# Weight loads, router sums, gate products and down products of a transformer layer on 8 cores

**Profile.** One profiled execution on the slowest core, in us unless ns is written; L12 is line 12 of the kernel. 1 busy time (PEld: TensorE's weight loads), 2 busy tenths in 40 slices (PEclk: granted clock), 3 DMA queues, 4 the chain that ended last, 5 costly groups with the idle time before them and its releaser, 6 DMA issues.

```text
span 2707.2 us, 50456 instructions; the slowest of 8 cores (2662.3 to 2707.2 us)
## 1 busy us (share of the span) xinstructions
PE 2495.4 (92%) x18476; PEld 1374.1 (51%) x18476; DVE 1334.1 (49%) x2141; ACT 980.6 (36%) x1467; POOL 389.5 (14%) x256
## 2 busy tenths in 40 slices
PE   5899999998899999999898899889899999998799
PEld 3455544443344444457677677767544444443344
DVE  6522766666742122257787788778422321211233
ACT  3433544444221021137676677667311111112000
POOL 0000000000000000001000100000274656450111
PEclk8899999998999999999999999999999999999899
DMA  5636999994344341556775687351477877655765
GB/s 181 186 111 135 169 150 171 165 167 114 117 153 161 116 138 35 156 162 108 133 122 119 121 126 127 67 60 41 96 199 159 215 181 190 161 156 115 211 220 203
DMA packets 399235, 387.00 MB, mean 143 GB/s; under 512 B 234352, under 2 KB 328176, under 8 KB 398960
## 3 DMA queue, kind: packets, MB, share of 16 engines
q1 hardware_dynamic: 370256, 276.26, 46.0%
q0 software_dynamic: 28704, 106.97, 15.8%
HBM read 240.29 MB, written 116.39 MB: 132 GB/s over the span
## 4 chain that ended last, share of the span: by engine, by line
PE 61%; DVE 13%; DMA 10%; issue 7%; ACT 6%; SPq 1%; DVEq 0%; PEldq 0%; ACTq 0%; POOL 0%; POOLq 0%
PE psum L217 42%; PE psum L1490 13%; PE psum L1535 7%; DMA stag<-qrow 4%; DVE pl L225 2%; ACT p L245 2%; DVE t1b L225 2%; DVE oo L225 1%; DMA oT<-OD 1%; DMA wld<-wqkv 1%; SPq L608 1%; DVE osm L248 1%; DMA wld<-wsgu 1%; DMA hTm<-hro 1%; DVE ph L236 1%
## 5 line engine op out<-in xcount | busy, mean ns | idle before, releaser
L217 PE MATMUL psum<-wb,xnT 128*128 128x512 bf16 x2304 | 529.2, 389 | 15.3 <-DVE t2b L225 9.6
L217 PE MATMUL psum<-vt,ph 128*128 128x129 bf16 (+1 forms) x4352 | 412.9, 221 | 58.3 <-DVE pl L225 34.3
L217 PEld LDWEIGHTS psum<-vt,ph 128*128 128x128 bf16 x4352 | 347.0, 99 | 141.1 <-issue 111.6
L217 PE MATMUL psum<-vt,pl 128*128 128x129 bf16 x2176 | 395.9, 224 | 12.8 <-issue 12.8
L1490 PE MATMUL psum<-gub,xgT 128*128 128x512 bf16 x1728 | 380.5, 380 | 5.3 <-DVE mh L225 3.2
L217 PEld LDWEIGHTS psum<-wb,xnT 128*128 128x128 bf16 x2304 | 224.8, 100 | 285.7 <-issue 42.5
L225 DVE TENSOR_TENSOR pl<-p,ph 128x1024 bf16<-128x1024 f32 (+1 forms) x288 | 336.0, 1167 | 56.8 <-DVE ph L236 26.8
L217 PE MATMUL psum<-xnT,guw 128*128 128x512 bf16 x1536 | 336.4, 382 | 3.4 <-DVE hh L225 3.4
L245 ACT ACTIVATE p<-psum 128x1024 f32<-128x1024 f32 (+1 forms) x288 | 279.8, 972 | 115.6 <-PE psum L217 106.0
L1490 PEld LDWEIGHTS psum<-gub,xgT 128*128 128x128 bf16 x1728 | 169.4, 98 | 210.6 <-issue 8.1
L217 PEld LDWEIGHTS psum<-xnT,guw 128*128 128x128 bf16 x1536 | 151.3, 99 | 187.8 <-issue 9.5
(11 more groups left out here) (185 smaller groups left out, 2412.1 us busy)
## 6 DMA issues: line engine op xcount, KB each, us to landing
wx<-wexp POOLq DMA_DIRECT2D x42, 1024.0 KB, 6.8
xqb<-xrem POOLq DMA_DIRECT2D x56, 512.0 KB, 7.6
XG<-zer SPq DMA_DIRECT2D x39, 512.0 KB, 5.5
YD<-yb SPq DMA_DIRECT2D x39, 512.0 KB, 3.4
wld<-wsgu SPq DMA_DIRECT2D x32, 512.0 KB, 4.6
wld<-wqkv SPq DMA_DIRECT2D x24, 512.0 KB, 7.3
xr<-xloc SPq DMA_DIRECT2D x16, 512.0 KB, 5.1
XN<-xrow SPq DMA_DIRECT2D x16, 512.0 KB, 2.8
```

The lines of the kernel that those rows point to most:

```text
L217: return PE.do(lambda e: e.matmul(o, lhsT, rhs, start=start, stop=stop, skip_group_check=skip), *toks, sig=sig)
```

**Starting point.**

| what | before |
|---|---|
| time, median of 3 (lowest to highest) | 2719.81 us (2706.24 to 2734.87) |
| profiled execution, its own time | 2708.8 us |
| its span on the slowest core | 2707.2 us |
| spans of the 8 cores | 2662.3 to 2707.2 us |
| TensorE busy with matmuls | 2495.4 us (92%) |
| VectorE, ScalarE, GpSimd busy | 1334.1, 980.6, 389.5 us |
| mean granted TensorE clock of the cores | 0.969 to 0.974 of full |

**Reference program.**

```python
xn = layernorm(x)                                  # x: (8, 2048, 1024)
q = (xn @ Wq.T).reshape(B, T, 16, 64)              # the same for k; v: (B, T, 8, 128)
q, k = rotary(rmsnorm(q)) / 8, rotary(rmsnorm(k))
attn = softmax(causal(q @ k.T))                    # 16 maps, two to a head
out = layernorm((attn1 - lam * attn2) @ v) * (1 - LAMBDA_INIT)
x1 = out @ Wproj.T
scores = sigmoid(xn @ gate_w.T + lb_bias)          # 8 experts
topw, topi = top_k(scores, 2); topw /= topw.sum()
for e in range(8):
    m = topi == e
    wmean = (topw * m).sum() / max(m.sum(), 1)
    x2 += where(m.any(-1), (silu(xn @ g[e].T) * (xn @ u[e].T)) @ d[e].T * wmean, 0)
x2 += (silu(xn @ sg.T) * (xn @ su.T)) @ sd.T       # shared expert, 1024 wide
return x + x1 + x2
```

**Patch.** The weights of the next sweeps are loaded in another place: the load of a piece is put out right behind the split of the piece before, four steps ahead of its own split, and the first ahead of the loop. The router's steps come at 1.2 per step in the second sweep (steps 16 to 31) and at 0.66 from step 32 on, where it was 60/78 = 0.77 throughout. A tile's gate logits take 16 matmuls in the place of 24: the high part of the tokens meets the high and low weights side by side (16 columns), and one more addition on VectorE joins the two halves. In the routing, 12 empty pieces in the place of 8 stand ahead of its three matmuls. A matmul of the down products waits for the split of its own row block of the weights in the place of all eight.

```diff
@@ gate_mm
         for cci in range(8):
-            for hl, g in ((0, 0), (0, 8), (1, 0)):
-                tk = mm(gb[:, 0:8], xnT[:, hl, cci, t * 128:t * 128 + 128],
-                        gst[:, cci, g:g + 8], n == 0, n == 23, *xT_tok[t], t_set,
-                        gl_tok[t % 2], sig=n == 23)
+            for hl, w in ((0, 16), (1, 8)):
+                tk = mm(gb[:, 0:w], xnT[:, hl, cci, t * 128:t * 128 + 128],
+                        gst[:, cci, 0:w], n == 0, n >= 14, *xT_tok[t], t_set,
+                        gl_tok[t % 2], sig=n == 15, skip=True)
                 n += 1
-        gl_tok[t % 2] = vcp(lgl[:, t, :], gb[:, 0:8], tk)
+        a = vcp(lgl[:, t, :], gb[:, 0:8], tk)
+        gl_tok[t % 2] = tt(V, lgl[:, t, :], lgl[:, t, :], gb[:, 8:16], AL.add, a)
@@ the loop of 96 steps
+    wnext = []
+
+    def w_ahead(i):
+        wnext.append((1 + i // 4, i % 4, *wload(wqkv[1 + i // 4, i % 4])))
+
+    w_ahead(0)
     for s in range(96):
         ch, t = divmod(s, 16)
         if ch == 0 and t + 5 < NT and t:
             ln_load(t + 5)
-        if ch + 1 < 6 and t % 4 == 0:
-            wnext = wload(wqkv[ch + 1, t // 4])
-        if ch + 1 < 6 and t % 4 == 2:
-            w_split(ch + 1, t // 4, *wnext)
+        if t % 4 == 2 and s // 4 < 20:
+            w_split(*wnext.pop(0))
+        if t % 4 == 2 and s // 4 + 1 < 20:
+            w_ahead(s // 4 + 1)
         if s >= 16:
-            due += 60.0 / 78.0
+            due += 1.2 if s < 32 else 0.66
             while due >= 1.0 and rq_at[0] < NQ + 4:
                 due -= 1.0
                 rq_step()
@@ routing
-        for _ in range(8):
+        for _ in range(12):
             yield
@@ dn_step
-        toks += [x for i in range(8) for x in dn_tok[i]]
         m = 0
         for ic in range(8):
             for hl, wl in ((0, 0), (0, 1), (1, 0)):
                 tk = mm(b, hT[:, ic, hl, tl * 128:tl * 128 + 128],
                         dnw[:, wl, ic, co * 512:co * 512 + 512], m == 0, m == 23, *toks,
-                        db_free[n % 2], sig=m == 23)
+                        *dn_tok[ic], db_free[n % 2], sig=m == 23)
                 m += 1
```

**Forecast.** TensorE was taken to bound the 96 steps and the shared expert. Savings of 13 + 5 + 3 + 2 = 23 us, with nothing later hiding them, gave 2697 us, with a range of 2677 to 2719 us.

**After the run.** Run time went down by 1.0%.

| what | before | after |
|---|---|---|
| time, median (lowest to highest) | 2719.81 us (2706.24 to 2734.87) | 2693.43 us (2681.42 to 2968.11) |
| ratio after / before, 95% interval | | 0.9897 (0.9854 to 0.994) |
| profiled execution, its own time | 2708.8 us | 2686.06 us |
| spans of the 8 cores in it | 2662.3 to 2707.2 us | 2654.2 to 2684.3 us |
| slowest core in it | 5 | 3 |

The ratio makes it 28 us faster (1 - 0.9897 = 1.03% of 2719.81), with an interval from 16 to 40 us.

The account below looks back on a forecast made before the run.

Parts of the forecast that it names:

- loading four steps ahead should take those waits away: Keys and queries sweeps: earlier weight loads end TensorE's waits for late router squares, 19.1 us in all; part of 13 us.
- The 13 us: Three stages of keys and queries: half of 26.6 us regained by earlier weight loads and fewer router steps behind step 32.
- 26.6 us: Three stages of keys and queries: TensorE's 16.6 us idle plus some 10 us lost to a granted clock below full.
- The rival, sweeps paced by the DMA engines and 2730 us: Query and key transposes pace the sweeps; seven moved router steps add 10 us to the second; 2730 us, no chance given.
- The routing's wait, 5 us forecast: Shared expert: TensorE's 5.1 us wait for the routing's counts goes whole, as its matmuls come a step later.
- The down products, 3 us forecast: In front of the down products: half of 6.3 us idle goes, as the last row blocks are still split last.
- The gate products, 2 us forecast: Early tiles: a third fewer gate products saves 4 us of 12.1, 2 counted, since normalization sets the pace.

**Why the prediction was right in the time and wrong in the cause.**

The forecast was 2697 us, in a range of 2677 to 2719 us; the kernel took 2693.43 us against 2719.81 us, 0.9897 of before (0.9854 to 0.994). The whole was forecast as 23 us: 13 in the sweeps of keys and queries, where earlier weight loads were to take the waits away and fewer router steps to make room, 5 for the routing's counts, 3 for the down products, 2 for the gate products.

**Main cause.** Two parts of about equal size made the kernel faster. One is the routing's matmuls, which come one gate-up step later, with the down products' own waits: with these alone the kernel took 0.9937 of before (0.9896 to 0.9979), the average span of a core fell by 11.3 us, and the two stretches that they touch by 9.7 us. The other is the router's new rate, 1.2 steps per sweep step in the second sweep and 0.66 behind it: with it alone TensorE's waits for the router's squares fell from 16.2 us (mean of the cores) to 0.4 us, the stretch from the first to the last square of keys and queries fell from 401.8 to 377.9 us by the medians of the cores and from 401.3 to 381.8 us by their means, 4.8 us of it came back in the second sweep, and the average span of a core fell by 11.4 us. Its ratio alone, 0.9991 (0.9954 to 1.0027), does not confirm it, so its size in the time of the slowest core is not shown. The early loads alone (average span up by 1.9 us) and the gate products alone (up by 0.1 us) gave nothing. The four together make 11.3 + 11.4 - 1.9 - 0.1 = 20.7 us, and the changed kernel's average span lay 20.1 us under that of before.

**The step that failed: "loading four steps ahead should take those waits away".** I had read one piece for which ScalarE stood idle 6.84 us, took it for the reason why the router's squares came late, and credited the early loads. With the early loads alone ScalarE waited for none of these sweeps' weights on any core, and TensorE waited for the squares as before: 17.4 us against 16.2, ratio 1.0013 (0.9976 to 1.0049). The changed kernel with its loads put back late kept the stage at 376.9 us. I also generalized from the slowest core: its 14.0 us of waits for weights were the most of any core, and the mean was 5.6 us. The 13 us came near the 11.4 us that the router's rate gave, but they were half of 26.6 us, with no reason for the half, and the lever that they were laid to first gave nothing. That this term fitted is luck.

**What makes the squares late.** A block's squaring is put out two router steps ahead of its matmuls. At 0.77 router steps per sweep step, two router steps are two or three sweep steps; at 0.66 they are three but for the joint with the dense stretch. Over the 8 cores of before, TensorE waited over 1 us for the squares at 38 of 160 blocks whose squaring stood two sweep steps ahead, and at 3 of 224 where it stood three ahead; of the 16.2 us, 15.0 stood at the twos. With as many router steps in these sweeps as the changed kernel has, but 0.77 to a step, it was 20 of 136 and 1 of 192, and in the changed kernel 1 of all 328. In the kernel before, TensorE was ready for a block 0.2 us after the end of its squares where they stood two ahead, and 5.3 us after where they stood three ahead (medians). What holds ScalarE up is seen in the timeline of before, core 5, for a block two steps apart (start us, duration, instruction, and in brackets the idle time before it and what ended it):

```profile
435.51 0.23 DVE L236 COPY st<-psum 128x16 f32<-128x16 f32 x2
435.69 0.21 ACT L245 ACTIVATE ri<-ss 128x8 f32<-128x8 f32 x1 [2.39 <-DVE st L236]
...
436.10 1.89 ACT L245 ACTIVATE xqs<-xqb 128x2048 bf16<-128x2048 bf16 x1
...
438.25 0.35 PE L217 MATMUL psum<-gst,xqb 128*128 128x17 bf16 x8 [1.56 <-ACT xqs L245]
```

ScalarE's program has the scale of the tile before (`ri`) ahead of the squaring, and it stood 2.39 us for VectorE; only then came the squares, and TensorE stood 1.56 us for them. The changed kernel has the same chain (core 6):

```profile
401.27 0.21 ACT L245 ACTIVATE ri<-ss 128x8 f32<-128x8 f32 x1 [2.52 <-DVE st L236]
...
401.69 1.89 ACT L245 ACTIVATE xqs<-xqb 128x2048 bf16<-128x2048 bf16 x1
...
402.82 0.35 PE L217 MATMUL psum<-gst,xqb 128*128 128x17 bf16 x8
```

ScalarE stood as long as before (2.52 us), and the squares still run when the router's matmuls start; but these belong to an earlier block, whose squares ended at 397.45 us, 5.4 us ahead. The chain was not shortened, it was given one more step.

**Number and spacing.** The rate changed two things, and the waits for squares are only a part of the stage's gain. With six blocks moved to the second sweep and the rest as close as before, the stage took 385.1 us, against 400.3 us as a mean of four profiles at the old rate (393.6 to 403.8 us); with the rest spaced too it took 376.6 to 377.9 us. So some 10 us (8 by the means of the cores), beyond the 4.8 that came back in the second sweep, go with the number, and some 8 us with the spacing. Both are estimates from few profiles, and about as large as the spread of the four. What the waits cost behind them is in it: by the means of the cores TensorE's idle time in the stage fell from 26.5 to 12.7 us, and what it lost by a granted clock below full from 12.8 to 5.8 us. TensorE's other waits in the stage, mostly for VectorE's evictions, did not fall (9.5 and 11.9 us).

**The rival, sweeps paced by the DMA engines and 2730 us.** It did not come: the DMA share stood at 1.00 to 1.05 in the changed kernel's stages, and TensorE was busy 97.72, 98.03 and 95.52 of 100 us there. The share did not tell that the engines set the pace. Its term was mis-sized too: the moved router steps were put at 1.4 us each, 10 us in all, by adding the busy times of two groups, and the second sweep grew by 4.8 us, on all cores where the clock held. Some six blocks came into it (203 more matmuls, at 32 a block), 0.8 us each. The two groups alternate and overlap, and the busy time of each counts the overlap; in the timeline a block of both takes 0.81 us from its start to the start of what follows.

**The routing's wait, 5 us forecast.** The direction was right and the size too small. The eight gate-up steps around it fell by 8.7 us, by 7.1 us with the later routing (and the down products' waits) alone, and by 2.0 us with the router's rate alone. The wait itself was 5.1 us on the slowest core and 6.8 us on another. The forecast priced the wait and left out the matmuls behind it that ran at the lower clock. On core 5 of before the wait and the clock stand side by side, the latter in the row of a stretch that begins 0.9 us before the wait's end:

```profile
739.27 0.58 PE L217 MATMUL psum<-rred,ones 128*128 128x16 f32 x2 [5.12 <-DVE rohb L236]
```

```profile
738.30:745.10 6.80, 5.83 (x17) 2.55 (x18) 4.77 (x7) 3.56 (x5) 0.00 (x0) 0.50 0.16 24
```

TensorE was busy for 5.83 us at half the clock (1.2 GHz in the place of 2.4), which costs some 2.9 us on top of the 5.1, 8 us in all; this is an estimate. The Trainium skill, "TensorE: Matmul & The Clock Gate", section "HAM oscillation — how this bites in real kernels", describes this: a wait long enough throttles the array, and the next work starts at the low clock. The trace agrees for this wait. Over the whole stretch the mean clock was 0.95 on core 5 before, 4.7 us of 94.7, and 0.98 on core 6 after, 1.7 us of 84.6.

**The down products, 3 us forecast, 2.9 measured.** The number was right, and only a part of the reason. As a mean of the cores TensorE's idle time there fell from 6.5 to 4.8 us, not by the 3 us forecast, and in two pieces in the place of one; the rest is the clock, 0.82 or 0.83 on all cores before, and 1.00 on three cores and 0.90 on five after. Whether the down products' own waits did this or the later routing, which was changed together with them, was not tested.

**The gate products, 2 us forecast.** TensorE's own work fell, but not the time. In the timeline of a tile in the first sweep, before (core 4) and after (core 6), the products and what follows them:

```profile
160.47 0.75 PE L217 MATMUL psum<-gst,xnT 128*128 128x8 bf16 x24
161.08 5.34 PE L217 MATMUL psum<-wb,xnT 128*128 128x512 bf16 x24
```

```profile
159.44 0.55 PE L217 MATMUL psum<-gst,xnT 128*128 128x16 bf16 x16
159.85 5.34 PE L217 MATMUL psum<-wb,xnT 128*128 128x512 bf16 x24
```

From start to start that is 0.61 us for 24 and 0.41 us for 16 products, 16 x 0.2 = 3.2 us saved in all. With this part alone the first sweep took 128.5 us against 126.8, and the average core 2690.6 us against 2690.5. TensorE's idle time in front of the transposes of the normalized tokens, nearly all of it for VectorE's low parts of them, was 39.9 us (mean of the 8 cores) with this part alone, against 36.0 us before and 37.0 to 37.3 us in the three kernels measured with it, so what the products gave up became waiting for normalization. I had kept half of the saving, and there was none. Each product takes some 25 ns from its start to the next, whether it has 8 columns or, after the change, 16 in every second one. This agrees with the Trainium skill, "TensorE: Matmul & The Clock Gate", section "Wait — 56ns, not 53.3ns?": a matmul start to start never takes under about 25 ns, however few its columns. The weight load that each product has also comes every 25 ns, so the trace does not tell which of the two sets the pace. Here such products are paid by their number.

**What stays open.** How much of the 28 us is the change's own: the kernel before took 2719.8 us as a mean where the changed kernel was measured, and 2710.3 and 2717.2 us on the two later occasions, and the ratios of the four parts alone multiply to 0.9947, or 14 us; the averages over the cores give 20 us. The measured time so close to the forecast is luck in this too. Four cores of the changed kernel's profile had a granted clock of about 0.81 for most of the time from 68 to 228 us and lost 8 us in the second sweep alone; the slowest core was one of them. None of the four kernels with a single part showed it. Both kernels that differ from the changed one in a single part showed it on four of their cores. But the kernel before, run beside those two, had 58 of 104 core clocks under 0.968 in its times, against 20 of 168 on the earlier occasion, and a mean of 0.967 against 0.971, which speaks for the chip or the hour and not the change; its trace of that occasion isn't there. Whether the changed kernel would be faster still without it is not settled. Nor is whether the early loads give a few us elsewhere: the changed kernel took 0.9897 of before with them, 0.9948 without, with overlapping intervals.

**What to carry to other kernels.**

When a periodic side job is woven into a main loop, look at the distance in main steps between its producer and its consumer, and at the shortest distance that the rounding gives, not at the mean: a rate of 0.77 mixed distances of two and three, and 15.0 of 16.2 us of waits stood at the twos. Look at the spread of a stage between profiles that do not touch it (here 393.6 to 403.8 us) before a difference of a few us is laid to an edit. A wait that stands next to a visible stall need not come from it; count the waits by what their instructions have in common before crediting a cure. Busy times of groups that alternate overlap and must not be added (1.4 us by the sum, 0.8 us in the timeline). A wait on TensorE can cost the slow matmuls behind it beside its own length, as the 5.1 us wait here did.

**What the runs showed of the hardware that was not expected.**

- A granted clock of about 0.81 held for 150 of some 160 us on four cores of one die, with TensorE busy 80.00 of 80 us in it on two of them; it is neither full nor half, and matmuls ran slower by about as much (533 from 140 to 220 us on core 0, 631 on core 5 of the same profile). In the two later profiles that have it, it stood on two cores of each die, and behind 264 us at the latest it did not come back on any core.
- A DMA share of 1.00 to 1.05 over 300 us did not tell that the DMA engines set the pace: with the router's new rate the sweeps ran 6% faster (376.6 against 401.8 us) at the same share.
- Small matmuls, each with its own weight load, took 25 ns from start to start (medians) with 1, 8, 16 or 17 columns.
